# Fewer warm-up matmuls, the first transposes ahead of K's products, and a later fill on Pool

**Profiler page.** One profiled execution on the slowest core, in us unless ns is written; L12 is line 12 of the kernel. 1 busy time (PEld: TensorE's weight loads), 2 busy tenths in 40 slices (PEclk: granted clock), 3 DMA queues, 4 the chain that ended last, 5 costly groups with the idle time before them and its releaser, 6 DMA issues.

```text
span 76.0 us, 1569 instructions; the slowest of 8 cores (74.2 to 76.0 us)
## 1 busy us (share of the span) xinstructions
PE 67.4 (89%) x587; PEld 44.8 (59%) x587; DVE 50.5 (66%) x114; ACT 40.8 (54%) x80; POOL 28.7 (38%) x39
## 2 busy tenths in 40 slices
PE   1999999999997899999998999979999899999700
PEld 1999968565453434335444553539888588888200
DVE  4565028669679798988999969453588842685710
ACT  0620062551538987888677867695562653456200
POOL 5959000300400059999999902100084451000000
PEclk9999999999999999999999999999999999999999
DMA  0989932533549803994000000000000000040022
GB/s 0 265 169 267 312 124 71 165 96 101 191 33 133 255 2 36 140 183 67 0 4 0 9 0 0 0 0 0 9 0 0 0 0 0 0 138 9 0 75 72
DMA packets 5944, 5.56 MB, mean 73 GB/s; under 512 B 560, under 2 KB 5168, under 8 KB 5936
## 3 DMA queue, kind: packets, MB, share of 16 engines
q1 hardware_dynamic: 3744, 3.41, 15.0%
q0 software_dynamic: 1328, 1.18, 12.0%
q10 hardware_dynamic: 864, 0.85, 4.3%
HBM read 4.52 MB, written 0.52 MB: 66 GB/s over the span
## 4 chain that ended last, share of the span: by engine, by line
PE 60%; DVE 22%; issue 4%; ACT 4%; POOL 2%; ACTq 2%; DVEq 0%; POOLq 0%
PE banks L924 11%; PE banks L946 9%; DVE neg_max L425 9%; PE banks L782 8%; PE banks L855 7%; PE banks L938 6%; PE banks L894 3%; PE banks L796 3%; PE banks L727 3%; DVE largest L441 2%; PE banks L762 2%; ACTq L213 2%; DVE stats L361 2%; DVE xn L386 2%; PE banks L799 1%
## 5 line engine op out<-in xcount | busy, mean ns | idle before, releaser
L425 DVE TENSOR_REDUCE neg_max<-banks 128x2 f16<-128x512 f32 x32 | 20.6, 691 | 3.1 <-PE banks L782 3.0
L614 ACT ACTIVATE probs<-banks 128x1024 f32<-128x1024 f32 x16 | 16.3, 1019 | 0.5 <-PE banks L817 0.5
L782 PE MATMUL banks<-k_stack,q_stack 64*128 64x256 f16 x64 | 10.9, 274 | 1.3 <-DVE neg_max L425 0.6
L817 PE MATMUL banks<-q_aug,k_stack 64*128 64x256 f16 x64 | 10.5, 274 | 0.0
L924 PE MATMUL banks<-xt_h,w 128*128 128x256 f16 x48 | 9.2, 273 | 0.5 <-DVE xt_l L467 0.5
L855 PE MATMUL banks<-probs,v_pad 128*32 128x256 f32 x128 | 9.2, 387 | 0.0
L924 PE MATMUL banks<-xt_l,w 128*128 128x256 f16 x48 | 9.2, 273 | 0.0
L608 ACT ACTIVATE q_aug<-banks 128x256 f16<-128x256 f32 x16 | 6.1, 384 | 5.5 <-PE banks L799 5.3
L782 PEld LDWEIGHTS banks<-k_stack,q_stack 64*128 64x128 f16 x64 | 3.6, 94 | 9.1 <-DVE neg_max L425 7.5
L946 PE MATMUL banks<-ident 128*128 128x128 f32 x34 | 7.0, 399 | 1.7 <-POOL ones L271 1.7
L639 ACT ACTIVATE probs<-banks 128x256 f32<-128x256 f32 x12 | 4.6, 384 | 6.7 <-PE banks L924 5.6
(11 more groups left out here) (84 smaller groups left out, 107.3 us busy)
## 6 DMA issues: line engine op xcount, KB each, us to landing
x<-in_x SPq DMA_DIRECT2D x2, 256.0 KB, 5.2
out<-x SPq DMA_DIRECT2D x4, 128.0 KB, 2.3
w<-in_wg POOLq DMA_DIRECT2D x1, 384.0 KB, 6.9
w<-in_wu POOLq DMA_DIRECT2D x1, 384.0 KB, 6.3
w<-in_wd POOLq DMA_DIRECT2D x1, 384.0 KB, 7.5
ctx_f<-in_ctx_t ACTq DMA_DIRECT2D x2, 128.0 KB, 5.4
wq_f<-in_wq SPq DMA_DIRECT2D x1, 256.0 KB, 5.6
wv_f<-in_wv SPq DMA_DIRECT2D x1, 256.0 KB, 8.7
```

What stands on the lines that cost most here:

```text
L425: nc.vector.tensor_reduce(neg_max[s % NEG_MAXES][:, :, HALF * e], bank(MAX_BANK[e]).rearrange("q (h k) -> q h k", h=NT), AXX, ALU.max, neg ...
L614: nc.scalar.activation(probs[b][:, p].rearrange("k e j q -> k e (j q)"), banks[:, first:first + 2, :], ACT.Exp).then_inc(pair_exp, 1)
L782: last = nc.tensor.matmul(bank(MAX_BANK[e])[:, N * h:N * (h + 1)], q_stack[b][half(e), column(b, p), P * h:P * (h + 1)], k_stack[b][half(e ...
L817: last = nc.tensor.matmul(bank(SCORE_BANK[s % 2] + e)[:, N * k:N * (k + 1)], k_stack[b][half(e), column(b, p), P * k:P * (k + 1)], q_aug[s ...
```

**Old kernel.**

| | before |
|---|---|
| median of 3 runs | 77.75 us (77.47 to 77.75) |
| profiled execution, its own time | 78.05 us |
| its span, slowest core | 76.0 us (cores 74.2 to 76.0) |
| TensorE busy | 67.4 us, 89% |
| VectorE busy | 50.5 us, 66% |
| ScalarE busy | 40.8 us, 54% |
| Pool busy | 28.7 us, 38% |
| chain that ended last | PE 60%, DVE 22%, issue 4%, ACT 4% |

**Reference program.**

```python
def _L0_xattn_ref(tokens, context, Wq, Wk, Wv, Wo, bo):
    Q = _split_heads(tokens @ Wq)
    K = _split_heads(context @ Wk)
    V = _split_heads(context @ Wv)
    scores = jnp.einsum('bhnd,bhmd->bhnm', Q, K) * SCALE
    attn = jax.nn.softmax(scores, axis=-1)
    out = jnp.einsum('bhnm,bhmd->bhnd', attn, V)
...
    return out @ Wo + bo
...
def _L0_ffn_ref(x, w_gate, w_up, w_down):
...
    gate = jnp.einsum('bsd,hd->bsh', x, wg)
    up = jnp.einsum('bsd,hd->bsh', x, wu)
    h = jax.nn.silu(gate) * up
    return jnp.einsum('bsh,dh->bsd', h, wd)
x = x + _L0_xattn_ref(_layernorm(x, axis=-1), ctx_768, ...)
x = x + _L0_ffn_ref(_layernorm(x, axis=-1), L0_ffn_w_gate, L0_ffn_w_up, L0_ffn_w_down)
```

**Patch.** The warm-ups become 13. The four transposes of the first sequence's `xn` are issued right behind them, and K's two products over the first 128 rows of the context follow together, where one of them stood ahead of the transposes. Pool waits for the first `xn` before it fills the four `neg_max` buffers.

```diff
-WARM_UPS = 17
+WARM_UPS = 13
...
             rstd_of(0)
+            pool.wait_ge(xn_done, 1)
             for padded in neg_max:
                 nc.gpsimd.memset(padded[:], 0.0).then_inc(pads_ready, 1)
             rstd_of(1)
...
             for n in range(WARM_UPS):
                 nc.tensor.matmul(bank(BRIDGE_BANK)[:, 0:P], ident[:], ident[:], start=True, stop=True)
+            transpose_x(0, XT_BANK[0])
             keys_wait(0)
-            keys_whole(0, 0)
-            transpose_x(0, XT_BANK[0])
-            keys_whole(0, 1)
+            for c in range(DK):
+                keys_whole(0, c)
             pe.wait_ge(ctx_rest_loaded, 16)
             keys_rest(0)
```

**Estimate beforehand.** The prediction took the slowest cores' opening to be bound by TensorE's order: 1.4 us from the earlier start, less 0.55 us at half rate, leaves about 0.8 us, so 77.75 - 0.8 gives about 77.0 us, range 76.6 to 78.5 us.

**After the run.** Run time went down by 0.5%.

| | before | after |
|---|---|---|
| median of 20 runs each | 77.72 us | 77.30 us |
| ratio, 95% interval | | 0.995 (0.9932 to 0.9968) |
| profiled execution, its own time | 78.05 us | 77.14 us |
| its span, slowest core | 76.0 us (core 0) | 75.1 us (core 3) |
| spans of the cores | 74.2 to 76.0 us | 74.2 to 75.1 us |

The kernel is faster by 0.5% (0.3% to 0.7%). The ratios leave out executions over 1.5% above the fastest of their kernel, here one of 83.96 us before and one of 79.61 us after. The profiled spans differ by 0.9 us, but 0.4 us of this is the tail of the last store: from the begin of VectorE's last residual to the end of the span, core 0 before took 76.0 - 71.68 = 4.3 us and core 3 after 75.1 - 71.20 = 3.9 us. In the work itself 0.48 us went, close to the 0.42 us between the medians.

A forecast was written before the change was run, and what follows sets the result against it.

The forecast's parts named there:

- The sum for a core with no late data: Opening of the slow cores: 1.4 us from an earlier start, less 0.55 us at half rate, leaves about 0.8 us.
- the earlier start: TensorE's opening: 13 warm-ups at 0.41 us end at about 7.0 us; transposes start at about 7.2, not 8.63 us: 1.4 us less.
- The give-back: TensorE behind the warm-ups: 1.1 us of real work runs at half rate until the clock rises, losing 0.55 us.
- the rise of the clock at 8.3 us: TensorE's opening: the clock goes from 1.2 to 2.4 GHz at about 8.3 us, as before the change.
- carried through to the end: From the opening to the kernel's end: the gain of about 0.8 us is kept because K and Q move together.
- Pool's later fill: Pool's fill of 1.35 us, moved behind the norm: shortens xn slightly, still far ahead of the first reduction; no separate gain.
- The rival: no rise of the clock behind the cut: Slow cores' opening: clock rises only behind K's products, 1.9 us of work takes twice as long, 78.25 us; slower 0.30.

**Why the prediction was right, and where its size was off.**

The prediction said 77.0 us, 0.8 us less, within 76.6 to 78.5 us. Measured were 77.30 us, a ratio of 0.995 (0.9932 to 0.9968): the direction and the range hold, the size came out at half.

**Main cause.** TensorE's warm-ups ended too late on the cores whose clock rose late: in the execution before, the same 17 took 5.45 us on one core and 6.98 us on another. Four fewer let the transposes of the normed x begin earlier: on core 0 before they began at 8.90 us, though their input was ready at 7.20 us; on core 6 after they began at 7.37 us. Putting 17 warm-ups back into the changed kernel gave 1.0008 of the time before (0.9981 to 1.0034), so no other part of the change makes the gain by itself. With the first norm and K's products fed from data that is there early, 13 warm-ups took 76.77 us and 17 took 77.86 us.

**The sum for a core with no late data: right in its result, by two errors that cancel.** The prediction took 1.4 us for the earlier start and gave back 0.55 us for work that then runs at 1.2 GHz, 0.85 us in all. On core 6, where nothing landed late, the last residual moved from 71.64 us to 70.81 us, 0.83 us. Neither term was that large. The first work behind the warm-ups began at 7.37 us in place of 8.43 us, 1.06 us earlier, and Q's products at 9.64 us in place of 10.46 us, 0.82 us earlier, so 0.24 us was given back.

The earlier start was too large because the prediction priced a warm-up at the mean of all 17, 0.41 us, and so let 13 of them end at 7.0 us. The last of the 17 had run at the full rate: 13 took 5.91 us, 0.45 us each, and ended at 7.57 us. The give-back was too large because the prediction put the rise of the clock at 8.3 us, for which its rows had no figure. At 0.45 us each 17 warm-ups would take 7.73 us; they took 6.93 us, so the last 0.8 us of them, from about 7.8 us on, ran at the full rate (an estimate from these rows). That the two terms left the right 0.8 us is luck.

**The step that failed: "carried through to the end".** It treated the slowest core as the same kind of core before and after. Eight cores run, and the slowest one sets the time. Before, the 17 warm-ups, up to 8.63 us, also hid loads that landed late: with 17 warm-ups in the changed kernel a core whose x landed at 5.40 us began its transposes at 8.28 us and was no slower than the cores held by warm-ups (their last residuals began at 71.55 and 71.56 us), and freeing the first norm and K from late loads left the time at 0.9988 of before (0.9965 to 1.0011). With 13 they hide them no longer, and the slowest core becomes one with a late load. In the profile after it was core 3, which waited 0.39 us for a piece of the context landed at 9.38 us; its last residual began at 71.20 us, 0.48 us ahead of the slowest before and 0.39 us behind core 6, which waited for nothing. Feeding K early alone did not help (0.9961, 0.9931 to 0.9990), because then a core whose x landed at 5.52 us came last. Only with both out of the way did the kernel reach 0.9868 of the time before. The missing half went to the arrival of the inputs, and not to a slower clock: with nothing late, the four warm-ups gave 0.9 us by the two ratios, 1.1 us by the medians. How it divides between x and the context is not shown. Once K was fed early, a first norm fed early as well took the ratio from 0.9961 to 0.9868, but a first norm fed early with the real context was not run, and in the profile after it was the context that held the slowest core.

**The part of the new order.** The prediction priced only the warm-ups. With the cut alone the kernel took 0.9979 of the time before (0.9949 to 1.0009), not clear of no gain, and the order and the later fill without the cut took 1.0008. The intervals of the cut alone and of the whole change overlap slightly, so whether the order adds to the gain stays open, and the traces show it going both ways. Which of the two inputs is ready first differs from core to core. Where K's weights are late, as on core 7 after the change, the transposes at 7.16 us run ahead of K's products at 7.86 us. Where x is late, K's products queue behind the transposes: with K fed early, the core that came last had K's weights at about 7.5 us, and began K's products at 8.89 us.

**Pool's later fill.** The prediction said that it shortens the norm slightly. The norm went from 1.01 us, 1.44 us on two cores, to 0.74 us, which matters only where the warm-ups end before it does. With the fill put back the kernel took 0.9966 of the time before (0.9945 to 0.9988) against 0.995 for the whole change; the two can't be told apart by time.

**The rival: no rise of the clock behind the cut.** It gave 78.25 us if the rise came only behind K's products. In the profile after the clock rose sooner. On core 6, whose warm-ups ran at the low rate to the end, the four transposes took 0.85 us at 7.37 us against 0.60 us for the same transposes before, and K's four instructions behind them 1.03 us; they began at 8.05 us at the full rate. The Trainium skill, "TensorE: Matmul & The Clock Gate", Part 4: PE-mode transpose, says that transposes don't count as busy in the way of products. Here the four transposes took 0.68 us from 7.37 us to K's begin at 8.05 us, where they took 0.44 us before and would take 0.88 us at half the rate, so some 0.5 us of them ran at the low rate directly ahead of the rise (an estimate from these rows). They did not keep it away; a longer run of transposes was not tried.

**What to carry to other kernels.**

Work that only keeps an engine busy while data loads costs time on the cores whose data is early, and hides the wait on the cores whose data is late. So before forecasting a cut, look at every core for the moment its first inputs land, take the later of warm-ups and arrivals on each, and then the slowest core. A gain that one core shows in full may reach the whole only in part, because the next cause has its own slowest core. When a run of equal work spans a change of the clock, price a cut of it at the rate of the part that stays, and not at the mean. And the order of the work behind the filler helps only on the cores where the inputs land in that order.

**What the runs showed of the hardware.**

**When the clock rises varies from core to core.** The same 17 warm-ups took 6.98 us on core 0 and 5.45 us on core 4 of one execution of the kernel before; 13 took 5.91 us on core 6 and 4.72 us on core 7 after the change. The column of the granted clock reads 1.00 through the opening all the same, so there the level has to be read from the rate: 13 warm-ups in 5.91 us are 0.45 us each, where K's products of twice as many columns take 0.43 us each later on. The Trainium skill, "TensorE: Matmul & The Clock Gate", Part 1, says that the moment depends on where the first matmul meets a monitor that runs freely; the spread among cores that all began at 1.65 or 1.66 us agrees.

**An idle stretch can take the clock back.** In one execution of the changed kernel with the fill put back, 79.93 us long, x landed so late on core 6 that TensorE stood still for 2.28 us:

```profile
1.66 5.30 PE L946 MATMUL banks<-ident 128*128 128x128 f32 x26 [1.66 <-POOL ones L271]
9.24 0.85 PE L716 MATMUL banks<-ident,xn 128*128 128x128 f32 x4 [2.28 <-DVE xn L379]
9.88 1.91 PE L740 MATMUL banks<-ctx_f,wk_f 128*128 128x256 f32 x4
```

The table of stretches of that core (stretch, its length, busy us of each engine, granted clock, share and rate of the transfers):

```profile
8.00:9.00 1.00, 0.00 (x0) 0.00 (x0) 0.83 (x2) 0.00 (x0) 1.00 (x5) 1.00 1.25 296
9.00:10.00 1.00, 0.76 (x5) 0.77 (x6) 0.18 (x1) 0.00 (x0) 0.43 (x2) 0.78 0.88 159
10.00:11.00 1.00, 1.00 (x4) 0.82 (x4) 0.00 (x0) 0.60 (x1) 0.00 (x0) 0.50 0.79 252
...
12.00:13.00 1.00, 1.00 (x5) 0.35 (x5) 0.00 (x0) 0.02 (x1) 0.00 (x0) 0.51 0.00 0
13.00:14.00 1.00, 1.00 (x5) 0.90 (x6) 0.60 (x2) 0.64 (x2) 0.00 (x0) 1.00 0.00 0
```

The granted clock fell to 0.50, which is 1.2 GHz, after the idle time and came back at about 13 us; K's four instructions took 1.91 us in place of 1.03 us. The warm-ups of this core had ended at 6.96 us, so a cut of warm-ups does carry this risk where x is late.

The medians hardly show this risk. Each of the four kernels with 13 warm-ups and the real x had one execution among its 9 to 20 that looks like this one: a single core at a span of 77.5 to 77.8 us and a mean granted clock of 0.977 or 0.978. The changed kernel's was the one of 79.61 us. None of over 70 executions with 17 warm-ups whose cores were recorded had such a core. Only the one above has a trace, so that x was late in the other three is not shown.
